# Unread identity products in TensorE's waits, from the convolution to the queries and in the first head's maxima

## What was changed

A helper `spare(to, count)` issues `count` products of the identity with 128 x 256 constants into a PSUM bank; nothing reads them. It is called 16 times, for 46 products, between the last part of the convolution and the queries, and in the first loop of `maximum` once in each unit from the third on.

```diff
+            def spare(to, count):
+
+                for _ in range(count):
+                    nc.tensor.matmul(bank[:, to, 0:2 * P], ident, const[:, 0:2 * P], start=True, stop=True)
+
...
             turn_prob(2)
+            spare(7, 1)
             apply_prob(2)
+            spare(7, 1)
             turn_prob(3)
+            spare(7, 1)
             pe_s.done(apply_prob(3), "pv0")
+            spare(7, 1)
             dve_s.wait(pe, "o0")
...
             pe_s.done(last, "o0_t")
+            spare(7, 1)
             dve_s.wait(pe, "o0T")
...
+            spare(7, 5)
             turn("xn2", xn, "xn2_t")
+            spare(7, 1)
             dve_s.wait(pe, "xT2")
...
             pe_s.done(last, "qkvh1")
+            spare(7, 5)
             act_s.wait(pe, "kq1")
...
             pe_s.done(last, "kv1")
+            spare(7, 2)
             dve_s.wait(pe, "kv_blocks")
...
             pe_s.done(last, "num_den")
+            spare(7, 12)
             turn("gated1", att1, "gated1_t", at=7)
+            spare(6, 1)
             dve_s.wait(pe, "gT")
...
+            spare(6, 5)
             turn("xn3", xn, "xn3_t")
+            spare(6, 1)
             dve_s.wait(pe, "xT3")
...
+            spare(7, 5)
             turn("xn4", xn, "xn4_t")
+            spare(7, 1)
             dve_s.wait(pe, "xT4")
...
             pe_s.done(last, "q4")
+            spare(7, 3)
             dve_s.wait(pe, "q4_parts")
...
             for m in range(EU + LEAD):
                 maximum(m)
+                if m >= 2:
+                    spare(6 + m % 2, 1)
             turn_maxima(0)
```

## What the kernel has to compute

```python
attn = lax.conv_general_dilated(attn0, kernels, ..., feature_group_count=B * H)   # layer 0, first block
p = jax.nn.softmax(jnp.where(mask, -jnp.inf, attn), axis=-1)
x = x + jnp.einsum('bhqk,bhkd->bhqd', p, v)... @ proj_W + proj_b
# second block: linear attention
num = jnp.einsum('bndh,bdmh->bnmh', q, kv); den = jnp.einsum('bndh,bdh->bnh', q, k_sum)
x = x + relu((ln(num / den) * (h + beta)) @ Wo + bo)
# third block: experts
x = x + sum(score[e] * (silu(x @ Wg[e]) * (x @ Wu[e])) @ Wd[e] for e in top2) + shared
# layer 1, first block: 128 queries, 12544 keys, 16 heads
scores = jnp.einsum('blhe,bshe->bhls', q, k)
out = softmax(scale * scores) @ v
```

## The kernel as it stood

| what | before |
|---|---|
| median of 3 runs | 922.49 us (921.63 to 923.22) |
| profiled execution, its own time | 927.35 us |
| span of the profiled execution | 925.6 us |
| TensorE matmul busy | 810.5 us, 88%, 7638 instructions |
| VectorE busy | 642.5 us, 69% |
| ScalarE busy | 510.8 us, 55% |
| granted TensorE clock, mean | 0.909 |

### Its profile

One profiled execution on the slowest core, in us unless ns is written; L12 is line 12 of the kernel. 1 busy time (PEld: TensorE's weight loads), 2 busy tenths in 40 slices (PEclk: granted clock), 3 DMA queues, 4 the chain that ended last, 5 costly groups with the idle time before them and its releaser, 6 DMA issues. The chain is left out here.

```text
span 925.6 us, 18760 instructions
## 1 busy us (share of the span) xinstructions
PE 810.5 (88%) x7638; PEld 602.7 (65%) x7638; DVE 642.5 (69%) x1085; ACT 510.8 (55%) x729; POOL 103.6 (11%) x102
## 2 busy tenths in 40 slices
PE   3999999999999999558749669999999999999655
PEld 2677667666767676348339537777777777776344
DVE  3667698787887878762234485888888888876341
ACT  1776786967869687512111114677677767775010
POOL 1322323132231312000001000000000000000010
PEclk9999999999999999878558855999999999999676
DMA  3276554575547553329493433789869888520000
GB/s 106 86 207 183 145 163 124 178 183 146 172 109 212 133 169 127 59 102 376 71 171 119 110 108 78 171 191 193 165 166 210 172 181 199 134 94 2 0 1 6
DMA packets 67465, 127.76 MB, mean 138 GB/s; under 512 B 10858, under 2 KB 38508, under 8 KB 66606
## 3 DMA queue, kind: packets, MB, share of 16 engines
q1 hardware_dynamic: 67380, 126.57, 53.1%
HBM read 86.97 MB, written 39.57 MB: 137 GB/s over the span
## 5 line engine op out<-in xcount | busy, mean ns | idle before, releaser
L1772 DVE TENSOR_REDUCE unit_max<-bank 128x1 f32<-128x512 f32 (+1 forms) x390 | 238.4, 655 | 41.5 <-PE bank L956 38.0
L1300 ACT ACTIVATE prob<-bank 128x1024 f32<-128x1024 f32 (+1 forms) x208 | 192.3, 973 | 89.4 <-PE bank L980 89.2
L980 PEld LDWEIGHTS bank<-q_stack,k_stack 49*128 49x128 f32 x1568 | 107.7, 197 | 16.0 <-ACT q_stack L1292 7.4
L956 PE MATMUL bank<-k_stack,q_stack 49*128 49x512 f32 (+1 forms) x416 | 107.2, 511 | 11.4 <-DVE unit_max L1768 5.7
L996 PE MATMUL bank<-prob,vals 128*32 128x128 f32 x3136 | 113.4, 283 | 0.2 <-issue 0.2
L980 PE MATMUL bank<-q_stack,k_stack 49*128 49x128 f32 x1568 | 107.7, 276 | 3.7 <-ACT q_stack L1292 3.4
L996 PEld LDWEIGHTS bank<-prob,vals 128*32 128x32 f32 x3136 | 83.8, 112 | 24.9 <-issue 20.4
L709 PE MATMUL bank<-eh,hw 128*128 128x512 f32 (+1 forms) x200 | 92.3, 584 | 0.9 <-DVE logits L1489 0.9
L680 PE MATMUL bank<-hc_high,w_high 128*128 128x512 f32 (+1 forms) x200 | 80.9, 406 | 8.4 <-ACT hc_high L1148 7.4
L1479 DVE SCALAR_TENSOR_TENSOR normed<-bank,b_centered,rstd_wide 128x512 f32<-128x512 f32 (+1 forms) x100 | 67.4, 728 | 20.1 <-ACT rstd_wide L1175 20.1
L1161 ACT ACTIVATE eh<-normed,hw 128x512 f32<-128x512 f32 (+1 forms) x100 | 80.1, 804 | 0.0
(11 more groups left out here) (307 smaller groups left out, 1155.4 us busy)
## 6 DMA issues: line engine op xcount, KB each, us to landing
k_stack<-k_scratch SPq DMA_DIRECT2D x288, 96.0 KB, 4.7
vals<-v_scratch SPq DMA_DIRECT2D x16, 833.0 KB, 5.3
v_scratch<-vst SPq DMA_DIRECT2D x12, 1088.0 KB, 10.1
hc_raw<-in_ctx_t SPq DMA_DIRECT2D x24, 512.0 KB, 4.1
k_scratch<-k_high SPq DMA_DIRECT2D x24, 512.0 KB, 5.0
k_scratch<-k_low SPq DMA_DIRECT2D x24, 512.0 KB, 5.9
k_stack<-k_scratch SPq DMA_DIRECT2D x96, 104.0 KB, 3.7
w_ffn<-in_l SPq DMA_DIRECT2D x4, 1920.0 KB, 15.5
```

Source lines behind the costliest of these rows:

```text
L956: last = nc.tensor.matmul(bank[:, at, 0:hi - lo], q_stack[half_rows[half], s, :], k_stack[s % NKB][half_rows[half], lo:hi], start=True, st ...
L980: last = nc.tensor.matmul(bank[:, at + half, t * T:(t + 1) * T], k_stack[s % NKB][half_rows[half], k * P:(k + 1) * P], q_stack[half_rows[h ...
L1300: A(prob[:, e % NPB, :, 0:width], bank[:, at:at + 2, 0:width], ACT.Exp).then_inc(c_exp, 1)
L1772: V.tensor_reduce(unit_max[:, s % 2, u, half:half + 1], bank[:, at[half], 0:width], AX_X, ALU.max, negate=True).then_inc(c_red, 1)
```

## Measured

Faster: a run takes 1.4% less time than it did.

| what | before | after |
|---|---|---|
| median | 922.86 us (921.63 to 924.49, 4 runs) | 910.06 us (906.66 to 912.79, 4 runs) |
| profiled execution, its own time | 927.35 us | 906.66 us |
| span of the profiled execution | 925.6 us | 904.8 us |
| granted TensorE clock, mean | 0.909 | 0.947 |

The ratio is 0.9858 with a 95% interval of 0.9816 to 0.9900: the change saves 12.8 us. The forecast was 898.0 us with a range of 892.0 to 909.0; the time lies 1.1 us above the range. Note that the two profiled executions differ by 20.7 us, far more than the medians: the one of before is slower than each of its four timed runs, the one after is the fastest of its four.

A forecast was written before the change was run, and what follows sets the result against it. The prediction took half-clock TensorE matmuls on a chain with VectorE, without overlap, as the bound where the change acts. Gains 14.5 + 2 + 9 - 1 = 24.5 us gave 898.0 us, range 892.0 to 909.0.

The forecast's parts named there:

- Layers: Convolution to queries: 31.41 busy us at half clock on the path; full clock saves 14.5 us, less about 1 us without waits.
- the price of 0.47 us: Cost of one unread product at full clock, two passes over 256 columns; twelve take 5.7 us in a 5.76 us wait.
- Queries and first maxima: Query products and first maxima save 2 us of their 15.23 us, since VectorE's reductions pace the rest.
- First head's loop: First head's main loop: nearly six half-clock steps before the clock returns would run at full clock, saving about 9 us.
- The loop's price: First head's main loop: a step takes 4.72 us at half clock, 3.17 us at full; nearly six steps, about 9 us.
- The waits filled leave TensorE about as busy as where it holds full clock.: Reason given for expecting full gain, in layers and first head: the clock holds once the waits are filled.
- The milder miss: Layers keep their gain, the first head's is lost: about 908 us; no chance of its own given.
- The strongest way to the other side: Clock falls anyway, spares overflow waits: some 45 by 20 us, 14 in maxima by 9 us; near 950 us; slower 0.05.
- The base of the sum: Whole kernel: the time from which the summed gain of 24.5 us was taken to reach 898.0 us.

## Review

### Why the prediction was right about the layers and wrong about the first head

The main cause of the 12.8 us (922.86 to 910.06 us) is the unread products in the waits of the layers, from the convolution to the queries. They hold TensorE's granted clock at 1.00 (2.4 GHz) from 443 to 477 us where it had been 0.50 (1.2 GHz) from 443 to 492.5 us, and the chain from the flip of the attention's result to the queries goes from 81.17 to 67.97 us. With these products alone the kernel took 909.4 us, ratio 0.9834 (0.9804 to 0.9864): the whole gain, within the noise.

- *Layers, forecast 14.5 us less 1 us for products that find no wait.* Measured 13.2 us, and 13.0 to 13.5 us in three more traces that have exactly these products in the layers. The mechanism held: on a chain of TensorE and VectorE the busy time at half clock is half saved. An unread product costs 0.45 us at full clock (24 passes in 5.35 us), close to the price of 0.47 us. That the 1 us fits is luck in this stretch: it went into the last expert product, which lost the clock behind an open wait of 2.3 us (3.21 us in place of 1.97 us). Where that wait was filled too, the stretch saved 14.4 us.
- *Queries and first maxima, forecast 2 us.* Measured 0.8 us with the whole change and 1.9 us with the layers' products alone (20.69 us against 22.60 us before): the maxima's own products added nothing here. TensorE waits for VectorE's reductions in this stretch; where only the maxima had their products and ran at nearly full clock, it took 23.03 us.
- *First head's loop, forecast 9 us.* This is the step that failed: the prediction took for granted that a clock held through the layers would also be held through the maxima and into the loop. In the first trace after, the clock fell behind a 1.35 us wait that the change leaves open and came back 9.9 us into the loop, which saved 8.0 us; in a second execution of the same program the loop saved 4.0 us (31.78 against 35.73 us). In a kernel with five more products at the end of the maxima (908.9 us) the clock fell among the first units, and the maxima took 8 us longer, mainly since a unit then takes 1.87 us in place of 1.06 us. In the medians the maxima's products, which were to carry the clock into the loop, brought nothing: 910.06 us with them, 909.4 us without.
- *The loop's price.* It was too low, not too high: the loop took 24.42 us where it ran at full clock throughout, 11.3 us less than before. The step of 3.17 us that the prediction took for full clock holds a weighing of 48 passes, the one of 4.72 us at half clock one of 32; a like step takes 2.74 us after the change (548.15 - 545.41).
- *"The waits filled leave TensorE about as busy as where it holds full clock."* True up to the last expert product's wait (31.09 of 34.00 us busy from 443 to 477 us); beyond it three waits of 2.3, 1.1 and 1.35 us and the loop's first steps stay open. With those three waits filled, the five executions compared took from 901.2 to 912.3 us at mean clocks of 0.958 to 0.945. The fastest is 3 us from the forecast of 898, but that it held the clock in the loop is an estimate from its mean clock, and nothing tried kept the clock in every execution.
- *The milder miss, "keeps the layers' gain and loses the first head's, about 908 us".* This is nearly what came, and it should have been the likeliest case. The strongest way to the other side, a clock that falls in the layers too, did not come, but for the last expert product. It priced 14 products in the maxima at half clock at 9 us, where 14 times its own 0.47 us make 6.6 us; the trace with five more products lost 8 us there, 6.5 us of them in eight units. The maxima's products alone made the kernel slower, 929.8 against 923.9 us, ratio 1.0062 (1.0044 to 1.0079). That this is the same overflow in executions that were not traced is argued, not shown.
- *The base of the sum.* The rows came from an execution of 927.35 us and the sum was taken from a median of 922.49 us. The pair of profiled executions differ by 20.8 us of span, the medians by 12.8 us. Against the forecast the two traces of the changed kernel lack 1.0 and 5.0 us in the loop, 1.2 us each in the maxima and under 0.6 us in the layers, and give back 2.5 and 1.1 us in the tail. The rest lies in executions without a trace and stays open: in which stretch the profiled execution of before is slower than its median is not known, its mean clock (0.909) being that of its other executions. A gain in a stretch that varies between executions cannot be read from one trace.

The tail behind the cross attention, whose instructions are the same, took 69.1 to 70.7 us in all six traces with the layers' products and 67.9 to 68.0 us in the two without: 1.1 to 2.8 us given back. In the first trace after, the granted clock there is 0.70 and 0.63, before it is 0.73 and 0.67 in stretches of about the same cut. Why the tail's clock falls otherwise is open. Open too is which condition makes the clock fall at one wait in one execution and at another in the next.

### What to carry to other kernels

Where TensorE alternates with another engine on a short chain, unread products that fit the waits at full clock buy back the half-clock time of the chain's own matmuls: here 13 us for 46 products. Where the other engine paced the stretch, as VectorE did the maxima, they bought nothing in it, and at half clock they no longer fitted and became the path (1.87 us a unit in place of 1.06 us). And a clock has to be followed from execution to execution: price a gain by several traces or by mean clocks of several runs before it is booked in full.

### What the runs showed of the hardware that had not been expected

TensorE can be busy without a gap and stay at half clock. In the kernel with five more products in the maxima it was busy 20.00 of 20.00 us from 520 to 540 us at 0.50; in the first head's loop it was busy 10.00 of 10.00 us for several rows in a row at 0.50, and the same mix of instructions at full clock, with 19.49 of 20.00 us busy from 600 to 620 us, holds 1.00. The moment of return differed: 9.9 us after the loop's first turned maxima in one execution of the changed kernel, about 19 us in another.

Nor did the length of a wait tell whether the clock falls behind it. Behind the same wait of 2.3 us the last expert product took 1.97 us in the two traces without the layers' products and from 2.64 to 3.44 us in the four that have them and leave this wait open.

The Trainium skill, "TensorE: Matmul & The Clock Gate", section "What's actually happening", says that the default state is throttled, and activity releases the throttle. The layers agree with it: their waits filled, the clock stayed at 1.00 from 443 to 477 us. The first head does not fit it so simply, as 20.00 of 20.00 us of busy time by the profile passed there at 0.50. The Trainium skill, "TensorE: Matmul & The Clock Gate", section "HAM oscillation — how this bites in real kernels", tells of short bursts between DMA waits that lose the clock each time; the traces here show it with waits on VectorE, the longest of them in the layers 5.76 us before the change, and a fall behind a wait of 1.35 us after it.
